# DLRM tower on one core: half-width one-hots, a fourth table kept in SBUF, another order of picks, and fewer pair reads

## The diff under test

The one-hot of a chunk is made by two instructions of 256 columns in place of one of 512; the semaphore is raised by the second. Four tables (0 to 3) stay in SBUF in place of tables 2, 5 and 8, and six are streamed. From step 1 on, the picks go 4, 0, 5, 1, 6, 2, 7, 3, 8, 9; in step 0 they go 0 to 9. A chunk's columns of the first layer are read from the scratch by 2 reads (104 and 13 pairs) in place of 5 (four of 26, one of 13), with the rows of the weights laid out to match. The ring of ids shrinks from 4 to 3, that of gathered rows from 10 slots to 8.

```diff
-RESIDENT = [2, 5, 8]
+RESIDENT = [0, 1, 2, 3]
-PIDS_RING = 4
+PIDS_RING = 3
+PICK_ORDER = [[4, 0, 5, 1, 6, 2, 7, 3, 8, 9] if s > 0 else list(range(NP)) for s in range(STEPS)]
...
-PAIR_READS = [[(r * LIST, LISTS_PER_CHUNK * c + r + 1, LIST) for r in range(LISTS_PER_CHUNK)]
-              + [(LISTS_PER_CHUNK * LIST, (13, 13 + CUT * (FEATURES + 1), 14)[c], CUT)] for c in range(CHUNKS)]
+LONG, LONG_STRIDE = 104, 7
+CUT, CUT_STRIDE = 13, 28
+PAIRS_PER_CHUNK = LONG + CUT
+PAIR_READS = [[(0, c + 1, LONG, LONG_STRIDE),
+               (LONG, (7, 7 + CUT * CUT_STRIDE, 14)[c], CUT, CUT_STRIDE)] for c in range(CHUNKS)]
-FLAT = 744
+FLAT = 768
-ROW_SLOTS = 10
+ROW_SLOTS = 8
...
-            for part, first, n in PAIR_READS[c]:
-                src = by_quad[:, first * GROUPS:first * GROUPS + n * one_on]
+            for part, first, n, stride in PAIR_READS[c]:
+                src = by_quad[:, first * GROUPS:(first + n * stride) * GROUPS]
                 src = src.rearrange("g (i x) -> i g x", i=n)[:, :, 0:GROUPS]
...
-                    nc.vector.tensor_scalar(onehot[:, c, :], pids[:, g % PIDS_RING, :], row_id[:, c:c + 1], None,
-                                            ALU.is_equal).then_inc(onehot_ready, 1)
+                    for cols in (slice(0, STEP // 2), slice(STEP // 2, STEP)):
+                        last = nc.vector.tensor_scalar(onehot[:, c, cols], pids[:, g % PIDS_RING, cols],
+                                                       row_id[:, c:c + 1], None, ALU.is_equal)
+                    last.then_inc(onehot_ready, 1)
```

More of the change, by code:

```diff
@@ L149, in row @@
         return DIM + hi * (hi - 1) // 2 + lo
-    return [row(start + (FEATURES + 1) * i) for reads in PAIR_READS for _, start, n in reads for i in range(n)]
+    return [row(start + stride * i) for reads in PAIR_READS for _, start, n, stride in reads for i in range(n)]
 def build(nc, gather_ids, pick_ids, bottom_t, tables, w_bottom, w_pairs, b1, w2, b2, w3, out):
@@ L273, in read_scratch @@
             by_quad = scratch[tile % TILES, :, :, :].rearrange("g f m -> g (f m)")
-            one_on = (FEATURES + 1) * GROUPS
-            for part, first, n in PAIR_READS[c]:
-                src = by_quad[:, first * GROUPS:first * GROUPS + n * one_on]
+            for part, first, n, stride in PAIR_READS[c]:
+                src = by_quad[:, first * GROUPS:(first + n * stride) * GROUPS]
                 src = src.rearrange("g (i x) -> i g x", i=n)[:, :, 0:GROUPS]
-                dst = x1[part:part + n, 1 + c, :].rearrange("d (g t m) -> d g t m", g=QUADS, t=UNIT_TILES)
+                dst = in_unit(x1[part:part + n, 1 + c, :])
                 queue.dma_start(dst[:, :, tile % UNIT_TILES, :], src).then_inc(loaded, 16)
@@ L387, in load_pids @@
                 s, n = divmod(g, NP)
-                act.dma_start(pids[:, g % PIDS_RING, :], pick_ids[s, n, :].partition_broadcast(128)
+                act.dma_start(pids[:, g % PIDS_RING, :], pick_ids[s, PICK_ORDER[s][n], :].partition_broadcast(128)
                               ).then_inc(pids_loaded[g % PIDS_RING], 16)
@@ L429, in copy_shared @@
                 if what == "pick":
-                    dst = features[:, :, :, NG + n, :].rearrange("d t m g -> d (t m) g")
+                    table = PICK_ORDER[s][n]
+                    dst = features[:, :, :, NG + table, :].rearrange("d t m g -> d (t m) g")
                     nc.scalar.copy(dst, bank[:, :].rearrange("d (g x) -> d x g", g=QUADS)).then_inc(shared_free, 1)
@@ L434, in copy_shared @@
                         load_pids(s * NP + n + PIDS_RING)
-                    if n in STREAMED and len(STREAMED) <= passing(s, n) + RING < STEPS * len(STREAMED):
-                        load_halves(passing(s, n) + RING)
+                    if table in STREAMED and len(STREAMED) <= passing(s, table) + RING < STEPS * len(STREAMED):
+                        load_halves(passing(s, table) + RING)
                 elif what == "h1":
@@ L621, in pick @@
                 g = s * NP + n
+                table = PICK_ORDER[s][n]
                 if s == 0:
                     pe.wait_ge(low_ready, n + 1)
-                elif n in STREAMED:
-                    z = passing(s, n)
+                elif table in STREAMED:
+                    z = passing(s, table)
                     pe.wait_ge(halves_loaded[z % RING], 16 * loads_of(z))
@@ L629, in pick @@
                     for half in range(HALVES):
-                        last = nc.tensor.matmul(dst, halves[:, slot_of(s, n), c, half, :], onehot[:, c, :],
+                        last = nc.tensor.matmul(dst, halves[:, slot_of(s, table), c, half, :], onehot[:, c, :],
                                                 start=(half == 0 and c == 0),
```

## What the kernel has to compute

```python
def reference(bottom, ids, tbl_0, ..., tbl_26, W1, b1, W2, b2, W3):
    e = stack([tbl_f[ids[:, f]] for f in range(27)], axis=1)   # 2048 x 27 x 128
    inter = einsum('bfd,bgd->bfg', e, e).reshape(2048, 27 * 27)
    z = concatenate([bottom, inter[:, TRIL_IDX]], axis=1)      # pairs i > j: 351 columns
    h = concatenate([z, bottom], axis=1)
    h = maximum(h @ W1 + b1, 0)                                # 512
    h = maximum(h @ W2 + b2, 0)                                # 256
    return h @ W3
```

## Baseline

| | |
|---|---|
| time, median of 3 runs (range) | 453.34 us (452.17 to 454.28) |
| the profiled execution: its own time / its span | 456.05 us / 454.2 us |
| busy: TensorE (PE), GpSimd (POOL), VectorE (DVE), ScalarE (ACT) | 379.1, 309.2, 184.0, 153.4 us |
| chain that ended last | PE 49%, POOL 28%, issue 8%, DMA 6%, SP queue 4%, ACT 3%, DVE 1% |
| mean granted TensorE clock | 0.932 of full speed |
| PE busy, 200 to 240 us | 38.54 of 40 us |
| PE busy, 80 to 120 us | 26.57 of 40 us |
| after 372 us: PE waits for the split columns of the first layer | 4.5 us (L641, tile `shared`), 6.9 us (L641, tile `prods`) |

### Profiler output for the unedited kernel

One profiled execution on the slowest core, in us unless ns is written; L12 is line 12 of the kernel. 1 busy time (PEld: TensorE's weight loads), 2 busy tenths in 40 slices (PEclk: granted clock), 3 DMA queues, 4 the chain that ended last, 5 costly groups with the idle time before them and its releaser, 6 DMA issues.

```text
span 454.2 us, 6613 instructions
## 1 busy us (share of the span) xinstructions
PE 379.1 (83%) x2464; PEld 332.0 (73%) x2464; DVE 184.0 (41%) x438; ACT 153.4 (34%) x261; POOL 309.2 (68%) x289
## 2 busy tenths in 40 slices
PE   0949636579399999999999998999999999969836
PEld 0738425569298877898887777988977779959735
DVE  5749915000313998000428981004079850020210
ACT  2224402144243122454532222635421216432402
POOL 5889977777777777777777777777777877202020
PEclk9979959599689999999999999999999999997969
DMA  8999756434443978744447988444458823312020
GB/s 232 294 358 367 251 217 146 163 98 100 102 98 80 288 270 246 267 115 102 101 102 209 289 280 257 156 101 107 98 159 239 315 99 95 74 40 48 0 49 2
DMA packets 62030, 75.07 MB, mean 165 GB/s; under 512 B 35837, under 2 KB 46607, under 8 KB 58414
## 3 DMA queue, kind: packets, MB, share of 16 engines
q10 hardware_dynamic: 9744, 33.04, 22.9%
q1 hardware_dynamic: 43230, 23.64, 18.8%
q0 software_dynamic: 9024, 17.96, 14.4%
HBM read 61.29 MB, written 13.32 MB: 164 GB/s over the span
## 4 chain that ended last, share of the span: by engine, by line
PE 49%; POOL 28%; issue 8%; DMA 6%; SPq 4%; ACT 3%; DVE 1%; DVEq 0%
POOL rows L308 28%; PE shared L630 19%; PE prods L712 14%; PE shared L641 7%; PE shared L663 5%; SPq L279 3%; PE turned L696 3%; DMA scratch<-products 2%; DMA rows<-in_tbl,gids 2%; PE prods L641 2%; SPq L269 1%; DMA x<-scratch 1%; DMA gids<-in_gather_ids 1%; ACT products L464 1%; PE shared L685 1%
## 5 line engine op out<-in xcount | busy, mean ns | idle before, releaser
L308 POOL DMA_INDIRECT rows<-in_tbl,gids x272 | 302.6, 1112 | 86.4 <-issue 82.0
L630 PE MATMUL shared<-onehot,halves 128*128 128x512 f32 x640 | 160.2, 407 | 20.7 <-DVE halves L509 10.9
L630 PEld LDWEIGHTS shared<-onehot,halves 128*128 128x128 f32 x640 | 122.0, 195 | 50.8 <-issue 18.7
L580 DVE TENSOR_SCALAR onehot<-pids,row_id 128x512 fp32r<-128x512 int32 x320 | 139.7, 497 | 23.7 <-PE shared L630 20.4
L712 PEld LDWEIGHTS prods<-features 128*108 128x108 f32 x1024 | 104.9, 182 | 8.0 <-issue 5.1
L712 PE MATMUL prods<-features 128*108 128x108 f32 x1024 | 107.5, 265 | 3.8 <-issue 2.2
L464 ACT COPY products<-prods 108x864 f32<-108x864 f32 x64 | 56.2, 878 | 57.0 <-PE prods L712 53.8
L696 PE MATMUL turned<-ident,rows 128*128 128x128 f32 x272 | 43.7, 284 | 33.0 <-DMA rows<-in_tbl,gids 31.6
L431 ACT COPY features<-shared 128x512 f32<-128x512 f32 x40 | 23.5, 586 | 118.0 <-PE shared L630 118.0
L696 PEld LDWEIGHTS turned<-ident,rows 128*128 128x128 f32 x272 | 33.2, 145 | 39.1 <-DMA rows<-in_tbl,gids 34.4
L562 DVE TENSOR_SCALAR hid<-hid,w_sb 128x256 f32<-128x256 f32 x8 | 3.1, 389 | 140.2 <-ACT hid L441 140.2
(11 more groups left out here) (24 smaller groups left out, 58.0 us busy)
## 6 DMA issues: line engine op xcount, KB each, us to landing
halves<-saved ACTq DMA_DIRECT2D x21, 1024.0 KB, 8.3
pids<-in_pick_ids ACTq DMA_DIRECT2D x40, 256.0 KB, 5.7
saved<-halves SPq DMA_DIRECT2D x7, 1024.0 KB, 8.0
scratch<-products SPq DMA_DIRECT2D x64, 91.1 KB
products<-in_tbl SPq DMA_DIRECT2D x10, 448.0 KB
rows<-in_tbl,gids POOLq DMA_INDIRECT x272
x<-scratch SPq DMA_DIRECT2D x184, 13.0 KB
x<-in_bottom_t SPq DMA_DIRECT2D x8, 128.0 KB, 3.2
```

The lines of the kernel that those rows point to most:

```text
L308: pool.indirect_dma_start(rows[:, q % ROW_SLOTS, j * DIM:(j + 1) * DIM], None, tables[f][:, :], bass.IndirectOffsetOnAxis(ap=gids[:, s, t ...
L580: nc.vector.tensor_scalar(onehot[:, c, :], pids[:, g % PIDS_RING, :], row_id[:, c:c + 1], None, ALU.is_equal).then_inc(onehot_ready, 1)
L630: last = nc.tensor.matmul(dst, halves[:, slot_of(s, n), c, half, :], onehot[:, c, :], start=(half == 0 and c == 0), stop=(half == HALVES - ...
```

## Forecast, written ahead of the run

Bound by GpSimd's gathers until 172 us, then TensorE nearly always busy, and the tail after 380 us by the scratch round trip. Sum: 453 + 3 - 10 - 5 = 441 us, range 424 to 470.

## Measured

New time over old: 1.0401, so slower.

The changed kernel took 472.51 us (median of 4 runs, 471.24 to 473.92) against 453.81 us before: a ratio of 1.0401, with a 95% interval of 1.0329 to 1.0472. It is slower by 4%. The profiled execution took 473.92 us, its span is 472.1 us.

What follows compares the result with a forecast made beforehand.

Steps and rivals of the forecast that it cites:

- shorter instructions let the gathers in sooner: In step 0, a gather takes 14.72 us while VectorE works without pause; halved one-hots were to return about 10 us.
- the halves' cost in the picks: In the picks, two halves at 0.45 to 0.6 us, 3.6 to 4.8 us a pick, mostly fitting below TensorE's 3.94: +3 us.
- The tail: After 380 us, fewer scratch reads issue sooner, twice ending ahead of a 4.5 us TensorE wait, most of which goes: -5 us.
- The rival: Halves near 0.3 us, VectorE pacing every step's picks, gathers starved longer: about 475 us; chance of slower 0.35.
- The fourth kept table: One more table kept in SBUF: counted as nothing, since no wait for a streamed table shows.

## Review

### Why the prediction was wrong

The main cause of the slowdown is the splitting of the one-hots. With the halves put into the kernel before and nothing else, it took 479.63 us against 453.44; with the halves taken out of the changed kernel, 448.14 us. They cost in two places.

**The step that failed: shorter instructions let the gathers in sooner.** The prediction saw that in step 0 a gather took 14.72 us while VectorE worked without a pause, and counted on shorter one-hots to give about 10 us of that back. The wait was read rightly; what ends it was not. In the trace before, the gather had lasted through many instructions of VectorE, not one: it was not waiting for the end of an instruction but for VectorE to stop. In the kernel before, the changed one and the three in which only the making of the one-hots was varied and no pause was added, the longest gather of step 0 ended 0.81 to 0.83 us after the last instruction of VectorE's row, whatever the length of the row. Halves keep VectorE busy longer without a gap, 4.28 us a pick for 3.25. The longest gather of step 0 became 22.53 us, the last gather of tile 3 began at 130.1 us in place of 119.9, and the picks of step 1 at 152.7 in place of 142.5: +10 us where -10 was forecast. All gathers of step 0 that took over 2 us, counted beyond the 0.95 us of a free one, were held 40.3 us where it had been 29.1. With halves put into step 0 of the kernel before and nowhere else it was 36.8 us, and the picks of step 1 began 7.6 us later than before. The runs that settle it made VectorE wait for its own last one-hot before each next chunk in step 0. That makes VectorE slower (5.97 to 6.39 us for the halves of a pick) and the kernel faster: 444.25 us against 472.51 for the changed kernel, 434.86 us against 454.70 for the kernel before.

The Trainium skill, page "SBUF — State Buffer", section "SBUF: two separate sides", tells of a port pair that VectorE, in its two-port modes, and GpSimd share and that the first takes for a whole instruction, and says that a DMA of the GpSimd queue waits while VectorE holds it. The trace agrees that these gathers wait for VectorE, but the wait went on past the end of an instruction: 22.53 us through four bursts of one-hots. In which mode VectorE ran, and what is held between two instructions, no run here shows.

**The term that was mis-sized: the halves' cost in the picks.** The prediction put two halves at 0.45 to 0.6 us, 3.6 to 4.8 us a pick against TensorE's 3.94, and then wrote "mostly this fits" and +3 us. The range held in step 0, where a pick's halves took 4.28 us back to back. It was too low in the later steps, where VectorE sets the pace: about 5.0 us (54 halves in 16.79 us, so 0.31 us each) while gathers ran between them. And the conclusion did not follow even from the range, since most of it lies above 3.94. VectorE paces the picks, TensorE needs 4.80 us for one where it needed 3.93, and the three pick stages of steps 1 to 3 together grew from 129.0 to 145.5 us: +16.5 us. The Trainium skill, page "VectorE: DVE Perf Modes", section "The TRN2 errata — SBUF-src ops pay a fixed extra latency per instruction", states a fixed cost per instruction and advises tiles of 512 elements or more. The trace agrees in kind: 0.41 us for 512 columns but 0.27 us for 256.

**The tail: the right mechanism, a little small.** Fewer reads were to save 5 us; the tail fell from 81.0 to 72.2 us. The 15 reads of a tile that took 6.25 us to issue became 6 in 2.64 to 3.48 us. TensorE's wait of 4.5 us for the columns is gone; the prediction spoke of it as coming twice, and the trace before has it once. With it went a cost that the forecast left out: after that wait the granted clock was 0.57 of full speed (409 to 415 us), about the lower of its two levels (1.2 and 2.4 GHz), and the next 24 matmuls took 5.27 us (first row, before); with no wait ahead of them they took 3.11 us (second row, after):

```profile
409.25 5.27 PE L641 MATMUL shared<-x_half,w_half 128*128 128x256 f32 x24 [4.47 <-DVE x_half L542]
431.20 3.11 PE L646 MATMUL shared<-x_half,w_half 128*128 128x256 f32 x24
```

With whole one-hots and all else as changed the tail was 72.0 us too. No run put the reads back alone, so that the reads brought the gain, and not the kept tables, the order or the rings, is read from these traces.

**The rival was the better forecast.** The prediction's own strongest case for a loss (a half near 0.3 us, VectorE pacing the picks, gathers starved longer) was priced at 475 us; the time was 472.51. It had the loss in step 0 (about 14 us forecast, 10 measured), in the later steps (12 forecast, 16.5 measured) and the gain in the tail (5 forecast, 8.8 measured) in its terms. That it came within 3 us is partly luck: its terms were off by about 4 us each, and the errors cancel. One part of it did not come about: gathers were not starved all through the later pick stages; one gather there took 15.55 us, in step 2, and the others ran mostly at 0.95 us. The fourth kept table, counted as nothing, the order of picks and the smaller rings were together near nothing: with whole one-hots, the picks of step 1 began 1.3 us later than before, and the pick stages together were as long.

### What to carry to other kernels

Where a stall spans many instructions of another engine, do not count on shorter instructions to end it: ask what ends it, and test that by itself. Here halves lengthened it, and a pause of VectorE after each chunk, one added wait, was worth about 20 us in the kernel before. Ahead of splitting an instruction on an engine that is nearly as busy as the bound one, multiply the measured pace of a row of them by their number and compare it with the time of the bound engine per item; if most of the range lies above, expect the engine to become the bound. And a long wait just ahead of matmuls can cost more than its length: here 4.5 us of waiting were followed by 24 matmuls that took 2.2 us longer, at a granted clock of 0.57.

### What the runs showed of the hardware that was not expected

- Indirect gathers of GpSimd can be held through many instructions of VectorE: 22.53 us for one that takes 0.94 us alone, and 23.23 us in the kernel with halves in step 0 only. The eight longest-held gathers, one of step 0 in each of five kernels and one of a later step in each of three, all ended 0.81 to 0.83 us after VectorE's last instruction of the row. VectorE's wait for its own last one-hot was enough to let them through.
- Whether a row of VectorE instructions shuts a gather out is not settled by the row alone. In step 2 of the changed kernel, 48 halves ran without a pause for 14.83 us (0.31 us each) and gathers passed at about 0.95 us; a little later 80 halves ran for 21.83 us (0.27 us each) and one gather took 15.55 us:

```profile
259.06 14.83 DVE L583 TENSOR_SCALAR onehot<-pids,row_id 128x256 fp32r<-128x256 int32 x48 [0.27 <-PE shared L635]
259.44 1.05 POOL L309 DMA_INDIRECT rows<-in_tbl,gids  x1 [0.30 <-issue]
...
276.14 21.83 DVE L583 TENSOR_SCALAR onehot<-pids,row_id 128x256 fp32r<-128x256 int32 x80
...
283.24 15.55 POOL L309 DMA_INDIRECT rows<-in_tbl,gids  x1 [2.46 <-PE turned L701]
```

  These two stretches are of one timeline (253 to 300 us). The pick stage with the shut-out gather was the shorter one, 46.5 us against 49.4 and 49.6, and so it was with the halves put into the kernel before (46.3 against 49.6 and 49.8) and with the pause in the changed kernel (46.1 against 49.8 and 49.6). So the gathers that pass slow VectorE down. What decides between the two stays open.
- Not every held gather needed a pause of VectorE. In step 0 of the kernel before, one of 3.70 us ended 0.12 us after a row of one-hots, while VectorE went straight on to split a table (40 to 62 us):

```profile
39.23 3.70 POOL L308 DMA_INDIRECT rows<-in_tbl,gids  x1 [0.30 <-issue]
39.56 3.25 DVE L580 TENSOR_SCALAR onehot<-pids,row_id 128x512 fp32r<-128x512 int32 x8
...
42.73 1.08 DVE L507 TENSOR_TENSOR halves<-products,halves 128x896 fp32r<-128x896 f32 x1
```
